# Attention scores from 32-row float32 products in place of bf16 stacks that go through DRAM

## The chip, the cores and the metric

The kernel runs on the 8 cores of one Trainium2 chip. Each core has four engines that compute and a sync engine: PE (TensorE, matrix products), DVE (VectorE), ACT (ScalarE), POOL (GpSimd) and SP, whose queue issues DMAs. Each engine works through its own queue in order, and the engines wait for each other at semaphores. The metric is the device time in microseconds of the slowest core.

## The reference, cut to what matters

A batch of 32 sequences with 128 tokens of 128 features goes through gated cross-attention with 16 heads of 8 features, and then through a gated feed-forward part with 16 experts, of which each token head takes two. The change touches the attention alone:

```python
q = split_heads(layernorm(x) @ Wq.T + bq)      # 16 heads of dk = 8
k = split_heads(ctx @ Wk.T + bk)
v = split_heads(ctx @ Wv.T + bv)
scores = einsum('bhqd,bhkd->bhqk', q, k) / sqrt(dk)
scores = where(mask == 0, -1e9, scores)
probs = softmax(scores)
out = (einsum('bhqk,bhkd->bhqd', probs, v) merged) @ Wo.T + bo
x = x + tanh(g_xattn) * out
x = x + tanh(g_ffn) * ffn(layernorm(x))        # top 2 of 16 experts per head
```

## The kernel before

Each core has four sequences, in two halves of two (`N` = 256 tokens). The work has two parts. The attention part fills the first 50 us or so, the expert part the rest. In the expert part 32 units are worked off: a first product (L1144), a Gelu on ACT (L926) and a second product (L1159). What has to be ready before it starts is `first_stacks` (L1118), the first stacked rows of the feed-forward input of half 0.

The attention part, for each sequence b and each quad i of four heads:

- `peaks(b, i)` on PE (L971 and L990): a mask product and one bf16 product of queries set apart by quad (`q_quads`) with keys set apart by head (`k_diag`) give approximate scores, and `peak(b, i)` on DVE (L497) takes their row maxima. The maximum only has to be near the true one, since it cancels in the softmax.
- `max_turn(b)` (L999) transposes the maxima, `shift(b)` on ACT (L831) negates them into `neg_m`, and a DMA on SP (`shift_rows`, L285) puts them as a row into `q_stk`.
- `shifted(b, i)` (L971 with mask_kb, and L1019) makes the scores proper, transposed, with the maximum subtracted. Here q and k are each split into three bf16 parts, and six products of parts are stacked as 48 rows for each head. To stack them the parts go to DRAM and come back: `k_store` and `q_store` (L267, L262), `load_stack` (L275). The other rows are a row of ones against the negated maxima and padding, and the key stacks are zero where a head has no part (memsets L343 and L675).
- `exps(b, i)` on ACT (L842) takes the exponential of one PSUM bank of 512 columns.
- `values_sum(b)` and `weights_sum(b)` (L1028) sum the probabilities with and without the values in four column tiles of 32, and `denominator(b)` (L541) and `attended(b)` (L546) divide.

Once both sequences of half 0 are done, `attn_out(0)` (L1055) projects, `residual(0)` adds, a second layer norm follows (DVE, with `rstd` on POOL), then `x2_turn(0)`, `h_proj(0)` (L1067), `h_split` on ACT, `h_parts` and `low` on DVE, and `first_stacks` (L1118).

Beside this run the preparations of the expert weights. `w1` is split into bf16 parts by ACT (`w_off`, L881 and L893) and POOL (`w_left`, L407, and `w_stk`, L410). On POOL, `w_left` stands behind two additions of a bias to x (`residual_bias`, L397), which wait for `tbo`, an instruction of DVE (L716) that stands behind the last of the sixteen maxima.

The order on every engine is written out by hand, as a list of calls at the end of the PE block and through the DVE, ACT, POOL and SP blocks. Names in the rows are those of tensors, with trailing numbers left out: `w_rep` is also the storage of the key stacks, `sb_b` is pack_b, `w_left` and `w_off` belong to w1, `xT` and `hT` are reused by both parts (`hT` also holds the raw values).

Of the kernel before, what the change touches and what calls it, by code (L numbers as in the profile page):

```python
# [14 lines left out]
BF16 = mybir.dt.bfloat16  # L15
# [7 lines left out]
P = 128  # L23
# [14 lines left out]
QK_STACK = PRODUCTS * DK  # L38
# [17 lines left out]
EARLY_PEAKS = 2 * QUADS  # L56
WARM_UP = 7
# [9 lines left out]
C_BQ, C_BK, C_BM, C_B2, C_GX, C_GF, C_HEAD, C_W1A, C_W1B, C_HALF, C_E, COLS = 0, 1, 2, 3, 5, 6, 7, 11, 12, 13, 14, 16  # L67
# [13 lines left out]
def build(nc, x0, pack_a, pack_b, pack_c, pack_d, pack_e, mask_q, mask_k, w1, out):  # L81
    with ExitStack() as stack:
# [6 lines left out]
        q_scr, k_scr, h_scr = (nc.dram_tensor(f"{n}_scr", [HALVES, P, PRODUCTS, N], BF16, kind="Internal").ap() for n in "qkh")  # L89
# [77 lines left out]
        peak_bank, exp_bank = bank[0:2], bank[2:4]  # L167
        turn_bank, mix_bank = bank[4], bank[5]
        pv_bank = bank[6:8]
# [9 lines left out]
        k_zero = [sem(f"k_zero{g}") for g in range(HALVES)]  # L179
# [6 lines left out]
        k_ps, k_high, k_rest, k_mid, k_low = (sem(n) for n in ("k_ps", "k_high", "k_rest", "k_mid", "k_low"))  # L186
        diag_ready = [sem(f"diag_ready{g}") for g in range(HALVES)]
        xT_ps, xT_sb, q_ps, q_high, q_rest, q_mid, q_low = (sem(n) for n in ("xT_ps", "xT_sb", "q_ps", "q_high", "q_rest", "q_mid", "q_low"))
        k_scr_in, q_scr_in, h_scr_in = ([sem(f"{n}_scr_in{g}") for g in range(HALVES)] for n in "kqh")
        stacks_in, h_stk_in = ([sem(f"{n}{g}") for g in range(HALVES)] for n in ("stacks_in", "h_stk_in"))  # L190
        rep_ps, rep_read = sem("rep_ps"), sem("rep_read")
        shift_in = [sem(f"shift_in{b}") for b in range(SEQS)]
        v_ps, v_raw_ready, v_sb = sem("v_ps"), sem("v_raw_ready"), sem("v_sb")
        peak_ps, m_ready, mT_ps, neg_m_sb = (sem(n) for n in ("peak_ps", "m_ready", "mT_ps", "neg_m_sb"))
# [29 lines left out]
        def peak_psum(k):  # L224

            return bank[k % 3] if k < EARLY_PEAKS else peak_bank[k % 2]

        def den_psum(b):

            return peak_bank[0][:, 0:S] if b == SEQ - 1 else pv_bank[b % 2][:, S:2 * S]  # L230

# [5 lines left out]
        def _(sp):  # L237
            sp.dma_start(x0_sb[:, :], x0).then_inc(x0_in, 16)
            sp.dma_start(packs["b"][:, :], pack_b).then_inc(b_in, 16)
            sp.dma_start(mask_qi[:, :, :], mask_q).then_inc(mq_in, 16)  # L240
            sp.dma_start(packs["d"][:, :], pack_d).then_inc(d_in, 16)


            sp.wait_ge(warm_ready, 1)
            for s in range(2):
                last_rows = q_stk[s * ROWS + 1 + QK_STACK:(s + 1) * ROWS, :, :, :].rearrange("p g t n -> p (g t n)")
                pad = ROWS - 1 - QK_STACK
                sp.dma_start(last_rows.rearrange("p (r n) -> p r n", n=512),
                             warm[0:pad, :].unsqueeze(1).broadcast_to([pad, HALVES * PAIRS * N // 512, 512])).then_inc(stacks_in[0], 16)

            def k_ones(g):

                sp.wait_ge(ones_ready, 1)
                sp.wait_ge(k_zero[g], 2)
                for s in range(2):
                    sp.dma_start(k_stk[s * ROWS:s * ROWS + 1, s, g, :, :], ones[0:PAIRS, :]).then_inc(stacks_in[g], 16)

            def store_first(n, p, ready, part, scr, scr_in):

                sp.wait_ge(ready, n + 1)  # L260
                r, count = FIRST_PART.index(p), FIRST_PART.count(p)
                sp.dma_start(scr[n, :, r:r + count, :], part[:, n, p:p + 1, :].broadcast_to([P, count, N])).then_inc(scr_in[n], 16)  # L262

            def store_second(n, count, r, ready, part, scr, scr_in):

                sp.wait_ge(ready, n + 1)
                sp.dma_start(scr[n, :, r:r + count, :], part[:, n, 0:count, :]).then_inc(scr_in[n], 16)  # L267

            def load_stack(n, scr, scr_in, stk, stk_in):

                sp.wait_ge(scr_in[n], 48)
                for s in range(2):
                    src = bass.AP(scr.tensor, scr.offset + n * P * PRODUCTS * N + s * QK_STACK * N,
                                  [[N, QK_STACK], [2 * QK_STACK * N, PAIRS], [1, N]])
                    sp.dma_start(stk(s)[s * ROWS + 1:s * ROWS + 1 + QK_STACK, n, :, :], src).then_inc(stk_in[n], 16)  # L275

            def k_store(n, p):
                count = p + 1
                store_second(n, count, (5, 3, 0)[p], (k_high, k_mid, k_low)[p], k_part, k_scr, k_scr_in)

            def shift_rows(b):

                sp.wait_ge(neg_m_sb, b + 1)
                half, first = b // SEQ, (b % SEQ) * S
                sp.dma_start(q_stk[0:P:ROWS, half, :, first:first + S], neg_m[:, b, :]).then_inc(shift_in[b], 16)  # L285

            def q_store(n, p):
                store_first(n, p, (q_high, q_mid, q_low)[p], q_part, q_scr, q_scr_in)

            def qk_loads(n):  # L290
                load_stack(n, k_scr, k_scr_in, lambda s: k_stk[:, s, :, :, :], stacks_in)
                load_stack(n, q_scr, q_scr_in, lambda s: q_stk, stacks_in)

            k_ones(0)
# [45 lines left out]
        def _(pool):  # L340
# [46 lines left out]
            for g in range(HALVES):  # L387
                values(g)
# [994 lines left out]
```

## Time and profile before

| | us |
|---|---|
| runs of the kernel, median (lowest to highest of 2) | 110.46 (109.16 to 111.77) |
| the profiled execution, its own time | 110.03 |
| its span on the slowest core (core 2) | 108.1 |
| spans of the eight cores | 101.7 to 108.1 |
| busy on core 2: PE, DVE, ACT, POOL | 86.8, 67.8, 60.5, 43.9 |

The span runs from the first to the last instruction of a core in one execution; what lies around it is not seen in the trace. A row of the timeline has start and duration in us, the engine, the line, the operation and its operands, and in brackets the idle time ahead of it and what ended it. Rows of products join several instructions, and a float32 product counts as two. Duration of a product includes the way through the array, so products that follow each other overlap in the rows; in the chain of waits they do not.

### The profile page before, as it was taken

Reading aid. Unit: us, or ns where it says so; the run is one execution under the profiler, and the core shown is the slowest. Engines: PE = TensorE matmul, PEld = TensorE weight load, DVE = VectorE, ACT = ScalarE, POOL = GpSimd, SP = SyncE. Lnnn points to the kernel's source line nnn. Section 1 sums busy time; section 2 is a strip of 40 time slices with the busy share of each in tenths; the row PEclk is TensorE's granted clock in tenths of the full one; section 3 lists DMA queues with packets and bytes.
Section 4 is the critical chain, followed back from the end, with each engine's and each line's share of the span. In section 5 each row is a group of like instructions: output and inputs, shape, how many; then the busy total and the mean of one; then the engine's idle time right before and its main releaser. Section 6 shows DMA issues by size and latency. Waiting matters only on the chain.

```text
span 108.1 us, 2782 instructions; the slowest of 8 cores (101.7 to 108.1 us)
## 1 busy us (share of the span) xinstructions
PE 86.8 (80%) x908; PEld 47.8 (44%) x909; DVE 67.8 (63%) x145; ACT 60.5 (56%) x87; POOL 43.9 (41%) x56
## 2 busy tenths in 40 slices
PE   4749169869899119999949889948999889999990
PEld 1134025426459017678734335513544344555570
DVE  4048799896555301434788599972986965795352
ACT  0075414408726004694499967998378747777610
POOL 6834970004957400354003366700088982141300
PEclk9996555999999975599999999995799999999999
DMA  0979513964905891002230003141000000000003
GB/s 9 236 216 285 165 34 84 207 139 104 325 9 139 188 326 47 0 0 79 76 109 9 0 14 110 30 116 29 0 0 6 0 0 0 6 3 0 0 6 97
DMA packets 10906, 8.66 MB, mean 80 GB/s; under 512 B 780, under 2 KB 10124, under 8 KB 10764
## 3 DMA queue, kind: packets, MB, share of 16 engines
q1 hardware_dynamic: 10460, 7.75, 27.0%
q10 hardware_dynamic: 432, 0.73, 2.4%
q8 instruction: 8, 0.13, 0.5%
q14 instruction: 6, 0.05, 0.2%
HBM read 5.55 MB, written 2.62 MB: 76 GB/s over the span
## 4 chain that ended last, share of the span: by engine, by line
PE 56%; DMA 16%; issue 9%; ACT 7%; DVE 6%; SPq 2%; DVEq 1%; ACTq 0%
PE psum L1144 14%; PE psum L1159 14%; DMA q_stk<-neg_m 6%; DMA sb_b<-pack_b 5%; PE psum L971 5%; DMA k_scr<-k_part 4%; PE psum L1028 4%; PE psum L1019 3%; ACT hid L926 3%; PE psum L1108 3%; PE psum L961 2%; PE psum L950 2%; PE psum L1177 2%; ACT L926 2%; SPq L275 2%
## 5 line engine op out<-in xcount | busy, mean ns | idle before, releaser
L926 ACT ACTIVATE hid<-psum 128x1024 f32<-128x1024 f32 x32 | 32.5, 1023 | 9.3 <-PE psum L1144 8.5
L1144 PE MATMUL psum<-h_stk,w_stk 128*128 128x256 bf16 x128 | 20.2, 283 | 2.5 <-ACT hid L926 2.5
L1159 PE MATMUL psum<-hid,sb_e 128*32 128x256 f32 x256 | 20.8, 398 | 0.0
L1144 PEld LDWEIGHTS psum<-h_stk,w_stk 128*128 128x128 bf16 x128 | 10.2, 99 | 16.2 <-issue 15.3
L842 ACT ACTIVATE prob<-psum 128x512 f32<-128x512 f32 x16 | 9.2, 596 | 12.3 <-PE psum L1019 12.0
L497 DVE TENSOR_REDUCE m_sb<-psum 128x4 f32<-128x512 f32 x16 | 10.6, 689 | 3.3 <-PE psum L990 2.4
L434 POOL TENSOR_TENSOR w_rep<-w_rep 128x512 f32<-128x512 f32 x7 | 9.1, 1321 | 8.4 <-DVE w_rep L665 6.1
L1019 PE MATMUL psum<-q_stk,w_rep 128*128 128x128 bf16 x64 | 7.6, 253 | 4.8 <-DMA q_stk<-neg_m 4.8
L1019 PEld LDWEIGHTS psum<-q_stk,w_rep 128*128 128x128 bf16 x64 | 5.7, 113 | 7.9 <-issue 6.4
L357 POOL TENSOR_SCALAR ve<-mv 128x2 f32<-128x2 f32 x4 | 1.0, 248 | 19.7 <-DVE mv L562 16.4
L990 PE MATMUL psum<-k_diag,q_quads 128*128 128x512 bf16 x15 | 6.6, 443 | 2.5 <-DVE q_quads L518 2.5
L1159 PEld LDWEIGHTS psum<-hid,sb_e 128*32 128x32 f32 x256 | 5.3, 109 | 6.8 <-issue 6.1
L971 PE MATMUL psum<-mask_qb,identb 128*128 128x512 bf16 x16 | 7.1, 445 | 1.3 <-DVE m_sb L497 1.3
L647 DVE TENSOR_TENSOR w_rep<-psum,prob 128x512 f32<-128x512 f32 x8 | 5.5, 689 | 4.0 <-PE psum L1108 4.0
L971 PE MATMUL psum<-mask_kb,identb 128*128 128x512 bf16 x16 | 7.2, 452 | 0.3 <-ACT prob L842 0.3
L665 DVE SCALAR_TENSOR_TENSOR w_rep<-psum,sb_a,w_rep 128x512 f32<-128x512 f32 (+1 forms) x7 | 4.6, 672 | 3.3 <-PE psum L1159 3.2
L1108 PE MATMUL psum<-gT,repb 128*128 128x256 bf16 x32 | 6.5, 287 | 0.0
L641 DVE TENSOR_SCALAR prob<-psum,sb_a 128x512 f32<-128x512 f32 x8 | 6.0, 744 | 0.0
L364 POOL TENSOR_TENSOR k_part<-k_left,k_part 128x256 bf16<-128x256 f32 x2 | 1.3, 670 | 10.2 <-ACT k_part L822 10.2
L551 DVE SCALAR_TENSOR_TENSOR x<-psum,tgx,x 128x256 f32<-128x256 f32 x2 | 1.0, 484 | 6.8 <-PE psum L1055 6.8
L541 DVE RECIPROCAL rden<-psum 128x128 f32<-128x128 f32 x4 | 3.8, 953 | 2.2 <-PE psum L1028 2.2
L653 DVE COPY w_rep<-psum 128x512 f32<-128x512 f32 x6 | 4.1, 687 | 1.1 <-PE psum L1108 1.1
(134 smaller groups left out, 150.6 us busy)
## 6 DMA issues: line engine op xcount, KB each, us to landing
sb_e<-pack_e SPq DMA_DIRECT2D x1, 1032.0 KB, 8.4
w_rep<-k_scr SPq DMA_DIRECT2D x4, 192.0 KB
q_stk<-q_scr SPq DMA_DIRECT2D x4, 192.0 KB
w_raw<-w SPq DMA_DIRECT2D x1, 512.0 KB, 4.3
sb_d<-pack_d SPq DMA_DIRECT2D x1, 384.0 KB, 9.3
k_scr<-k_part SPq DMA_DIRECT2D x2, 192.0 KB, 3.3
q_scr<-q_part SPq DMA_DIRECT2D x2, 192.0 KB, 2.1
h_scr<-h_part SPq DMA_DIRECT2D x2, 192.0 KB, 2.1
```

Source lines behind the costliest of these rows:

```text
L434: nc.gpsimd.tensor_tensor(z[:, g, 0, f, :], z[:, g, 0, f, :], z[:, g, 1, f, :], ALU.add).then_inc(z_sum, 1)
L497: nc.vector.reduce_max(m_sb[:, b, :, 2 * i:2 * i + 2].rearrange("p s t -> p t s"), peak_psum(k)[:, :].rearrange("p (t s n) -> p t s n", s= ...
L641: nc.vector.tensor_scalar(held(k), pv_bank[k % 2][:, :], col(C_B2 + k % 2), None, ALU.add).then_inc(y_read, 1)
L647: nc.vector.tensor_tensor(gate_rows(z, k).rearrange("p f n -> p (f n)"), rep_bank(k)[:, :], held(k), ALU.mult).then_inc(rep_read, 1)
L842: nc.scalar.activation(prob[:, b % PROB_BUFS, i, :], exp_bank[k % 2][:, :], ACT.Exp, scale=float(DK) ** -0.5).then_inc(prob_sb, 1)
L926: nc.scalar.activation(hid[:, n % HID_BUFS, :], psum[:, slot:slot + 2, :].rearrange("p k n -> p (k n)"), ACT.Gelu).then_inc(hid_sb, 1)
L971: mm(dst[:, :], identb[:, :], mask_tile[:, b, :].unsqueeze(1).broadcast_to([P, IN_QUAD, S]), start=True, stop=False, skip_group_check=True)
L990: mm(peak_psum(k)[:, :], q_quads[:, g, i, first:first + S], k_diag[:, b, :, :].rearrange("p j n -> p (j n)"), start=False, stop=True, skip ...
L1019: last = mm(exp_bank[s][:, r * S:(r + 1) * S], k_stk[:, s, g, t, first:first + S], q_stk[:, g, t, first:first + S], start=False, stop=True ...
L1108: last = mm(rep_bank(k)[:, odd * N:(odd + 1) * N], repb[:, first:first + P], gT[:, g, pair, :], start=True, stop=True)
L1144: last = mm(bank[2 * (n % 2) + k // 2][:, k % 2 * N:(k % 2 + 1) * N], w1_stk[:, tile * P:(tile + 1) * P], h_stk[:, g, f, :], start=True, s ...
L1159: last = mm(pv_bank[k % 2][t * 32:(t + 1) * 32, n % 2 * N:(n % 2 + 1) * N], at["w2"][:, tile * 32:(tile + 1) * 32], hid[:, n % HID_BUFS, t ...
```

## The change

- q and k are kept once in bf16 (`q_bf`, `k_bf`, for the maxima) and once in float32 (`q_full`, `k_full`). The three-way split, the DRAM stores and reloads, `q_stk`, the key stacks and their memsets, and the four DMAs of negated maxima are gone.
- POOL sets the float32 queries apart by head, `queries_apart` into `q_diag`: eight products of 128x256.
- Scores of a sequence now lie in four PSUM banks, one for each quad: `score_masks(b)` (four mask products), `scores(b)` (four float32 products of 32 rows with 512 columns), `shifted(b)` (four bf16 products of 32 rows of ones with `shifts`, which subtract the maxima).
- `max_turn` transposes maxima that are spread over 128 rows, and DVE, no longer ACT, makes `shifts` from them.
- `exps` work on two banks, 1024 columns, so there are eight.
- `peaks` rotate over two banks throughout. Keys, queries and values of the projections get other banks; `values_sum` and `weights_sum` share one bank for all sequences.
- The input loads: pack_c and mask_k move from ACT's queue to SP's, and w1 and pack_e are issued directly behind them.
- Orders: `diagonal()` on DVE moves ahead of `identb` and `norm1(0)`; ACT loads its table with a product on `spare`; four more warm-up products follow `k_proj(0)`; `denominator(0)` and `attended(0)` move ahead of `peak(3, 1)`; the second `w_off` on ACT moves ahead of `exps(2, 0)`.

The order on PE from the last products for maxima to the projection, before (mask_qb is the mask of the maxima, mask_kb that of the scores, v_blk the values, sb_d holds the ones of the denominators):

```order
L971 MATMUL psum<-mask_qb,identb 128x512
L990 MATMUL psum<-k_diag,q_quads 128x512
L1028 MATMUL psum<-prob,v_blk 32x128 x16
L971 MATMUL psum<-mask_kb,identb 128x512
L1019 MATMUL psum<-q_stk,w_rep 128x128 x4
L999 MATMUL psum<-sb_b,m_sb 16x128
L1028 MATMUL psum<-prob,sb_d 32x128 x32
L1028 MATMUL psum<-prob,v_blk 32x128 x16
```

The same place after the change:

```order
L889 MATMUL psum<-mask_qb,identb 128x512
L906 MATMUL psum<-k_diag,q_quads 128x512
L938 MATMUL psum<-q_diag,k_full 128x512 x4
L957 MATMUL psum<-prob,v_blk 32x128 x16
L948 MATMUL psum<-shifts,ones 128x512 x4
L957 MATMUL psum<-prob,sb_d 32x128 x16
L915 MATMUL psum<-sb_b,m_sb 128x128
L889 MATMUL psum<-mask_kb,identb 128x512 x4
L938 MATMUL psum<-q_diag,k_full 128x512 x4
L981 MATMUL psum<-sb_d,attnT 128x128 x2
```

Sequence 0's values_sum and weights_sum have moved ahead of this place, and all four masks and scores of sequence 3 (the last L889 and L938) now stand ahead of attn_out(0) (L981).

On ACT the part of the exps, before:

```order
L842 ACTIVATE prob<-psum 128x512 x4
L881 ACTIVATE w_off<-w_raw,sb_a 128x1024
L831 ACTIVATE neg_m<-psum 16x128
L842 ACTIVATE prob<-psum 128x512 x5
L893 ACTIVATE w_off<-w_left,sb_a 128x1024
```

And after:

```order
L751 ACTIVATE prob<-psum 128x1024 x2
L796 ACTIVATE w_off<-w_raw,sb_a 128x1024
L751 ACTIVATE prob<-psum 128x1024 x2
L800 ACTIVATE w_off<-w_left,sb_a 128x1024
L751 ACTIVATE prob<-psum 128x1024 x3
```

The second w_off, which waits for POOL's w_left, stood behind all exps of sequence 2 and one of sequence 3; now it stands ahead of the first exps of sequence 2.

The core of the diff:

```diff
-            for p in range(3):
-                k_store(0, p)
-            for p in range(3):
-                q_store(0, p)
-            qk_loads(0)
-            shift_rows(0)
...
+            def queries_apart(g):
+
+                pool.wait_ge(q_all, g + 1)
+                for j in range(IN_QUAD):
+                    nc.gpsimd.tensor_scalar(q_diag[:, g * SEQ:(g + 1) * SEQ, j, :], q_full[:, g, :].rearrange("p (b n) -> p b n", n=S),
+                                            col(C_HEAD + j), None, ALU.mult).then_inc(q_diag_ready, 1)
...
+            def shift(b):
+
+                dve.wait_ge(mT_ps, b + 1)
+                nc.vector.tensor_tensor(shifts[:, b, :, :], turn_bank[:, 0:S].unsqueeze(1).broadcast_to([P, IN_QUAD, S]),
+                                        cols[:, C_NEG:C_NEG + IN_QUAD].unsqueeze(2).broadcast_to([P, IN_QUAD, S]),
+                                        ALU.mult).then_inc(shifts_ready, 1)
...
             peak(3, 0)
+            denominator(0)
+            attended(0)
+            shift(2)
             peak(3, 1)
             peak(3, 2)
             peak(3, 3)
...
+            exps(1, 0)
+            exps(1, 1)
             act.wait_ge(w1_left_ready, 1)
             nc.scalar.activation(w1_off[:, :], w1_left[:, :], ACT.Copy, scale=col(C_W1B)).then_inc(w1_off_ready, 1)
...
+            exps(2, 0)
+            exps(2, 1)
...
+            def scores(b):
+
+                g, first = b // SEQ, (b % SEQ) * S
+                if b % SEQ == 0:
+                    pe.wait_ge(q_diag_ready, IN_QUAD * (g + 1))
+                for i in range(QUADS):
+                    rows = slice(32 * i, 32 * (i + 1))
+                    mm(score_bank[i], k_full[rows, g, first:first + S], q_diag[rows, b, :, :].rearrange("p j n -> p (j n)"),
+                       start=False, stop=False, skip_group_check=True)
+
+            def shifted(b):
+
+                pe.wait_ge(shifts_ready, b + 1)
+                if b == 0:
+                    pe.wait_ge(ones_ready, 1)
+                for i in range(QUADS):
+                    rows = slice(32 * i, 32 * (i + 1))
+                    last = mm(score_bank[i], ones[rows, 0:S], shifts[rows, b, :, :].rearrange("p j n -> p (j n)"),
                               start=False, stop=True, skip_group_check=True)
+                    if i % 2 == 1:
+                        last.then_inc(e_ps, 1)
```

## Rows read from the trace of the kernel before

**Rows 1.** Spans of the cores, from the first to the last instruction.

```profile
core 1: 102.0 us, clock 0.965
core 2: 108.1 us, clock 0.903
...
core 5: 104.4 us, clock 0.951
```

**Rows 2.** The chain of waits of core 2: start us, us, what.

```profile
33.67 6.46 DMA q_stk<-neg_m
...
41.70 0.96 PE psum L1055 x4
42.66 0.43 PE psum L971
...
46.21 1.02 PE psum L1028 x32
...
48.47 0.51 PE psum L1067 x2
...
51.65 0.83 PE psum L1118 x6
...
57.17 0.57 PE psum L1159 x8
```

**Rows 3.** Timeline of PE, core 2.

```profile
40.26 0.58 PE L1019 MATMUL psum<-q_stk,w_rep 128*128 128x128 bf16 x4 [4.79 <-DMA q_stk<-neg_m]
```

**Rows 4.** Timeline of DVE, core 2.

```profile
11.52 3.20 DVE L518 COPY q_quads<-q_part 32x256 bf16<-32x256 bf16 x4 [1.06 <-ACT q_part L818]
...
15.66 0.68 DVE L497 TENSOR_REDUCE m_sb<-psum 128x4 f32<-128x512 f32 x1
...
20.76 0.96 DVE L518 COPY q_quads<-q_part 32x256 bf16<-32x256 bf16 x4
...
31.57 0.28 DVE L716 TENSOR_SCALAR tbo<-sb_d,tgx 128x128 f32<-128x128 f32 x1
```

**Rows 5.** Timeline of POOL, core 2.

```profile
11.60 1.84 POOL L343 MEMSET w_rep<- 128x1024 f32 x2
13.53 2.03 POOL L373 TENSOR_SCALAR mask_kb<-mask_ki 128x512 bf16<-128x512 int32 x1
...
26.43 1.42 POOL L384 TENSOR_TENSOR v_blk<-hT,sb_d 128x256 f32<-128x256 f32 x2
...
32.06 0.74 POOL L397 TENSOR_TENSOR x<-x_sb,tbo 128x256 f32<-128x256 f32 x1 [0.97 <-DVE tbo L716]
...
34.12 2.13 POOL L407 TENSOR_TENSOR w_left<-w_raw,w_off 128x1024 f32<-128x1024 f32 x1 [0.63 <-ACT w_off L881]
```

**Rows 6.** Timelines of core 1, DVE and PE.

```profile
29.91 0.28 DVE L716 TENSOR_SCALAR tbo<-sb_d,tgx 128x128 f32<-128x128 f32 x1
...
45.46 0.72 PE L1118 MATMUL psum<-h_part,pickb 128*96 128x256 bf16 x5
```

**Rows 7.** Timelines of core 5, DVE and PE.

```profile
30.78 0.28 DVE L716 TENSOR_SCALAR tbo<-sb_d,tgx 128x128 f32<-128x128 f32 x1
...
48.82 0.83 PE L1118 MATMUL psum<-h_part,pickb 128*96 128x256 bf16 x6
```

**Rows 8.** The page's clock row of core 2: 40 slices of 2.7 us, tenths.

```profile
PEclk9996555999999975599999999995799999999999
```

**Rows 9.** Groups of core 2 up to 60 us, by form.

```profile
L926 ACT ACTIVATE hid<-psum 128x1024 f32<-128x1024 f32 x5 | 4.9, 1023 | 0.2
...
L541 DVE RECIPROCAL rden<-psum 128x128 f32<-128x128 f32 x4 | 3.8, 953 | 2.2 <-PE psum L1028 2.2
...
L893 ACT ACTIVATE w_off<-w_left,sb_a 128x1024 bf16<-128x1024 f32 x1 | 1.1, 1139 | 0.0
...
L546 DVE TENSOR_TENSOR attnT<-psum,rden 128x128 f32<-128x128 f32 x4 | 1.1, 276 | 0.4 <-DVE rden L541 0.3
```

More of the change, by code:

```diff
@@ L240, in _ @@
             sp.dma_start(mask_qi[:, :, :], mask_q).then_inc(mq_in, 16)
+            sp.dma_start(packs["c"][:, :], pack_c).then_inc(c_in, 16)
+            sp.dma_start(mask_ki[:, :, :], mask_k).then_inc(mk_in, 16)
             sp.dma_start(packs["d"][:, :], pack_d).then_inc(d_in, 16)
[L244 to L262, printed above, removed]
@@ L517, in quads_apart @@
                     rows = slice(32 * i, 32 * (i + 1))
[L518 to L524 removed]
+                    nc.vector.tensor_copy(q_quads[rows, g, i, :], q_bf[rows, g, :]).then_inc(quads_ready[g], 1)
             def low(g, part, left, mid_ready, done):
@@ L716, in _ @@
             nc.vector.tensor_scalar(tbo[:, :], at["bo"], tgx[:, 0:1], None, ALU.mult).then_inc(tb_ready, 1)
-            denominator(0)
-            attended(0)
+            shift(3)
             denominator(1)
@@ L724, in _ @@
             ln2(0)
+            denominator(2)
+            attended(2)
             dve.wait_ge(e_in, 16)
@@ L811, in _, with with_bias @@
             act.dma_start(packs["a"][:, :], pack_a).then_inc(a_in, 16)
-            act.dma_start(packs["c"][:, :], pack_c).then_inc(c_in, 16)
-            act.dma_start(mask_ki[:, :, :], mask_k).then_inc(mk_in, 16)
-            def high(g, source, ready, bias, part, done):
+            def with_bias(g, dst, source, ready, bias, done):
                 act.wait_ge(ready, g + 1)
-                nc.scalar.activation(part[:, g, 0, :], source[:, 0:N], ACT.Identity, bias=col(bias)).then_inc(done, 1)
@@ L820, in middle @@
[L820 to L822 removed]
+                nc.scalar.activation(dst, source[:, 0:N], ACT.Identity, bias=col(bias)).then_inc(done, 1)
             def x_copy(g):
                 act.wait_ge(xT_ps, g + 1)
[L826 to L831 removed]
+                nc.scalar.copy(xT[:, g, :], heads_bank[:, 0:N]).then_inc(xT_sb, 1)
@@ new lines, in exps @@
+            def exps(b, h):
+                act.wait_ge(e_ps, PIECES * b + h + 1)
+                if h == 0 and b >= PROB_BUFS:
+                    act.wait_ge(pv_ps, b - PROB_BUFS + 1)
+                    act.wait_ge(den_ps, b - PROB_BUFS + 1)
+                nc.scalar.activation(prob[:, b % PROB_BUFS, 2 * h:2 * h + 2, :].rearrange("p i n -> p (i n)"),
+                                     psum[:, 2 * h:2 * h + 2, :].rearrange("p i n -> p (i n)"), ACT.Exp, scale=float(DK) ** -0.5).then_inc(prob_sb, 1)
@@ L844, in _ @@
+            act.wait_ge(warm_ready, 1)
+            nc.scalar.activation(spare[:, :], warm[:, 0:1], ACT.Tanh)
             act.wait_ge(a_in, 16)
@@ L1206, in _ @@
             k_proj(0)
+            for _ in range(WARM_ON):
+                mm(peak_bank[0], warm[:, 0:P], warm[:, :], start=True, stop=True)
+            x_turn(0)
+            q_proj(0)
             v_proj(0)
-            x_turn(0)
             k_proj(1)
-            q_proj(0)
             peaks(0, 0)
@@ L1214, in _ @@
             peaks(0, 2)
+            q_proj(1)
             peaks(0, 3)
-            q_proj(1)
+            v_proj(1)
             peaks(1, 0)
@@ L1327 @@
     cols[:, C_HALF], cols[:, C_E] = -0.5, np.e
+    for j in range(IN_QUAD):
+        cols[j::32, C_NEG + j] = -1.0
     ones_h = np.zeros((P, 4, 32), np.float32)
```

344 lines of the change are left out of this document (128 added, 216 removed).

## The prediction

> **What bounds the kernel now.** I read the spans of the cores first [rows 1]: the reader is to see that the cores, which do the same work on different data, end between 101.7 and 108.1 us, so whatever differs between them lies on the path. The table of times puts the profiled execution at 110.03 us for a slowest span of 108.1, so 1.9 us lie around the span; the median of the runs shown is 110.46, and I work from 110.03 and its core 2.
>
> Next the chain of waits [rows 2] gives the landmark for all sums: first_stacks, the L1118 products that open the expert part, start at 51.65 on core 2. From there to the end are 108.1 - 51.65 = 56.5 us; core 1 has 102.0 - 45.46 = 56.5 and core 5 104.4 - 48.82 = 55.6 [rows 1, 6, 7]. So the expert part costs the same everywhere and the change touches no loop in it; what counts is when L1118 starts. The second landmark is tbo on DVE (L716), the instruction behind the sixteenth maximum: 31.57 on core 2, 29.91 on core 1, 30.78 on core 5 [rows 4, 6, 7]. From tbo to L1118 core 1 needs 15.55 us, core 5 18.0, core 2 20.1. The chain shows why: on core 2 a DMA of the negated maxima, queued behind the other reloads on SP, holds PE for 4.79 us [rows 2, 3], and after that idle time the clock row shows half speed (1.2 GHz) until about 48 us [rows 8]. Take the round trip away and the part between the landmarks should fall to the engines' own work.
>
> **Up to the sixteenth maximum.** The four copies into q_quads take 3.20 us the first time and 0.96 the second [rows 4]; the first time two memsets of the key stacks and the mask product run on POOL [rows 5]. Both memsets go. The Trainium skill, SBUF — State Buffer, "Who interferes with whom", says that a VectorE copy in a two-port mode and a GpSimd instruction block each other for a whole instruction; these rows agree, and by it mask_kb (2.03 us), which stays, could still meet the copies. From rows alone I take back 2.24 at best and, with mask_kb in the way of two copies, 1.3. q_proj(0) no longer stands behind k_proj(1): a 256-column float32 product is 0.51 in the chain at 2.4 GHz [rows 2], about 0.9 at half clock, so the first copy starts 0.9 earlier. x_turn(0) stays where it is, as the k_diag products now stand ahead of norm1(0). The first maximum, at 15.66 before, comes at about 13.4.
>
> From there PE sets the pace. A 512-column bf16 product is 0.43 in the chain at 1.2 GHz [rows 2], so 0.22 at 2.4. Up to the last peaks PE now has 31 such products (6.7), x_turn, q_proj, v_proj of half 1 (1.9), three sets of four score masks (2.6), four turns with their gaps (0.5), scores twice, shifted twice, and values_sum and weights_sum of sequence 0 (1.02 each [rows 2]). Scores are four 32-row float32 products of 512 columns. One alone is twice 0.43 (0.51 less the drain, for 256 columns), 0.86. Four in turn are 3.4; four at once 0.86 plus a drain. No row has row tiles. The nearest are the 32-column tiles of L1159: four products in eight passes take 0.57, against 0.51 for one full product of the same 256 columns [rows 2], so column tiles run together. I take 1.0 for scores and, in the same way, 0.35 for shifted; the bounds are 0.96 and 3.6, and 0.3 and 0.9. The sum is 6.7 + 1.9 + 2.6 + 0.5 + 2.0 + 0.7 + 2.0 = 16.4. Half clock at the start adds 1.3: before, the clock row has it from about 9 to 19 us [rows 8]; I let it end at 14, since PE's queue has no such gap as before the first q_quads copy. Waits add about 1.2: denominator(0), attended(0) and shift(2) (0.95 and 0.28 [rows 9], and about 0.7, the price of a maximum over as many elements [rows 4]) now stand on DVE ahead of peak(3,1). Starting at 12.4 with the first product, peaks(3,3) ends at 31.3, its maximum at 32.0, and tbo follows. So tbo is not earlier than before (31.57): what the start gains, values_sum(0), weights_sum(0) and the float32 scores take.
>
> **From tbo to L1118.** ACT now waits for w1_left ahead of exps(2,0), where it was behind exps(3,0). POOL forms w1_left only after the two residual_bias adds, and these wait for tbo: 0.28 for tbo, then on POOL 32.06 to 36.25 before, of which 0.63 was a wait for w_off that is now long done, so 3.6 [rows 4, 5], then w1_off 1.14 and two exps at the price of the 128x1024 activation, 1.02 each [rows 9]. That is 32.0 + 0.3 + 3.7 + 1.2 + 2.1 = 39.3. Without that wait exps(2,0) could start when shifted(2) is done, about 33.7; this stall is 3.5 us and takes the place of the DMA wait. Behind it in PE's queue stand score_masks(3), scores(3) and attn_out(0). The last two masks and scores(3) take 0.5 + 1.0, so attn_out(0) starts at 40.8 (41.70 before, [rows 2]). Then: attn_out 0.7, residual, statistics, rstd and norm as before 3.3 together, x2_turn at 44.8, the copy, exps(3,1) ahead of h_split on ACT (1.02, partly beside h_proj), h_split, h_parts and low 2.2: L1118 at 48.9. The chain from tbo is 16.9 us against 15.55, 18.0 and 20.1. PE stands idle for about 3.4 us in the stall; on core 2 the 4.79 us of idle time were followed by half clock [rows 3, 8]. If the clock falls here too, masks, scores(3) and attn_out cost 0.5 + 0.9 + 0.5 more; if not, nothing. With 3.4 us nearer to 4.79 than to none I take 1.3 of the 1.9 for the slowest core: L1118 at 50.2, span 50.2 + 56.5 = 106.7, time 106.7 + 1.9 = 108.6.
>
> What costs nothing: q_diag on POOL, eight products of 128x256. Bounds from the mask product (2.03 for 512 columns) and from v_blk (0.71 for 256 [rows 5]) are 0.7 to 1.0 each; the first four are done by 17.2, scores(0) asks at 19; the second four by 22, scores(2) asks at 31. If mask_kb came 2 us later they would hold scores(0) by that much less 1.9. The input loads all go out from SP in the first 5 us; w1 and pack_e come earlier than their users, and pack_c, now behind mask_q, reaches stats(1) within a microsecond of its old time. The shift by VectorE replaces ACT's copy and a DMA of its row; exps over two banks are eight at 1.02 in place of sixteen, and ACT waits anyway.
>
> A rule weighed: the Trainium skill, TensorE: Matmul & The Clock Gate, "Part 3: Packing small matmuls", gives 3.07 times for four 32-row tiles, which makes scores 1.1 us and changes nothing; the same section has products start and end strictly in their order. This is the mechanism of the first rival's lower end.
>
> **Rivals.** (1) The row tiles do not overlap. Float32 products go in two passes (x2 for L1067 in the chain, [rows 2]), and if a tile's second pass must end before the next tile's can start, only neighbours overlap: five passes of 0.43, 2.15 for scores. Two scores before tbo and scores(3) behind the stall add 3 x 1.15 = 3.5, and the half clock 1.5 more on every core: 113.6. If all run in turn, scores cost 2.5 more each and shifted 0.5 twice, 8.5 in all: 117.1. It decides once scores cost over 2 us. For it: no row shows row tiles, and each has a 128-column float32 weight to load. Against: L1159's eight passes in 0.57. (2) The stall is not met in full, or the first half runs ahead: PE is busier from 9 us on than before, the clock may not fall at all, and a core like core 1, with tbo at 29.9, shows what a good start gives. With tbo at 30.0 on all cores and 16.9 behind it, L1118 is at 46.9 and the time 46.9 + 56.5 + 1.9 = 105.3. For it: the first maximum comes 2.3 us earlier, and with full clock from 9 us on the 1.3 above go too. Against: 2 us more PE work stand ahead of tbo. (3) The change does not remove the wait but hides it: if exps(2,0) waits for w1_left wherever the maxima end, undoing only the DMAs is worth nothing on a fast core (core 1 had L1118 at 45.46), and only the slow cores gain. That is inside the forecast.
>
> **How the numbers follow.** Forecast 0.46 (own range 107 to 111), rival 1 0.22, rival 2 0.32. The range is 104.3 to 114.0: it leaves out the all-in-turn end and a little below rival 2. A measurement of this kernel tells about 2% from no change, that is 108.3 and 112.7 around 110.46. Faster by over 2%: 0.30 of rival 2 and 0.13 of the forecast's lower part, 0.43. Slower: rival 1 less its share within 2%, 0.19. Same: 0.38.
>
> **What would show it.** Right: a wait of ACT at w1_off (L800) of 3 us or more that POOL w1_left ends; PE idle ahead of the score masks of sequence 3; scores groups of four with starts within 0.1 us and a whole of about 1.0; q_quads copies at about 1 to 2 us; tbo near 32; L1118 within 1 us on all cores. Wrong: scores over 2 us (rival 1); tbo below 30.5 (rival 2); a tail from L1118 that is not 55.6 to 57.

## The result and the profile after

| | before | changed |
|---|---|---|
| median time, us | 109.89 (10 runs, 108.25 to 112.69) | 114.38 (11 runs, 114.19 to 116.28) |
| profiled execution, us | 110.03 | 114.38 |
| slowest span, us | 108.1 (core 2) | 112.5 (core 5) |
| spans of the cores, us | 101.7 to 108.1 | 110.3 to 112.5 |

Some executions of either kernel ran in a slower state of the chip; the medians here take in all executions, the ratios, here and below, the fast ones alone. The ratio is 1.049, with an interval of 1.045 to 1.054: the change makes the kernel 5.4 us slower by the ratio, 4.5 by the medians. The forecast of 108.6 missed with its sign, and the time lies 0.4 us outside the range. The wait for the maxima is gone, and the spread over the cores with it (2.2 us where it was 6.4): every core now has the same, longer way. The landmarks are the same as before, under new line numbers: tbo is L636, the second w_off L800, attn_out L981, norm L409, x2_turn L864 and first_stacks L1044.

The clock row of the page of the changed kernel, core 5, with slices of 2.8 us. It answers to [rows 8]:

```profile
PEclk9999999999999976995579999999999999999999
```

Half clock at the start is gone. There are two dips in its place, one at 39 to 45 us and one at 51 to 59.

Against the kernel before, tbo comes 2.8 us later on the slowest cores (34.34 against 31.57), and 1.4 later in the middle of the eight (32.9 against 31.5). From tbo to first_stacks all cores now need 21.7 to 22.3 us, where they needed 15.5 to 20.1. So most cores lose behind tbo, and the slowest ones lose on both sides of it.

The timeline of DVE and POOL of core 5, around tbo and around the second norm: start, duration, engine, line, operation, and in brackets the idle time ahead of it and what ended it:

```profile
13.94 1.29 DVE L419 TENSOR_REDUCE m_sb<-psum 128x4 f32<-128x512 f32 x2
...
34.34 0.28 DVE L636 TENSOR_SCALAR tbo<-sb_d,tgx 128x128 f32<-128x128 f32 x1
...
48.03 2.62 DVE L409 TENSOR_SCALAR xn<-x,mv,rs 128x128 f32<-128x128 f32 x2 [1.44 <-POOL rs L277]
...
34.82 0.73 POOL L317 TENSOR_TENSOR x<-x_sb,tbo 128x256 f32<-128x256 f32 x1 [10.44 <-DVE tbo L636]
35.51 0.73 POOL L317 TENSOR_TENSOR x<-sb_c,tbo 128x256 f32<-128x256 f32 x1
36.19 2.13 POOL L327 TENSOR_TENSOR w_left<-w_raw,w_off 128x1024 f32<-128x1024 f32 x1
...
47.20 0.72 POOL L277 TENSOR_TENSOR rs<-ve,sb_a 128x2 f32<-128x2 f32 x1
47.89 2.12 POOL L330 TENSOR_TENSOR w_stk<-w_left,w_off 128x1024 bf16<-128x1024 f32 x1
```

Two things are to be seen. w_left is ready only at 38.3, 4.0 us behind tbo, which is the distance that the prediction had. And the two instructions of the norm take 2.62 us in place of 0.60, because w_stk started on POOL 0.14 us ahead of them: 47.89 + 2.12 is 50.01, and the norm ends at 50.65, that is, it does its 0.6 us of work after POOL's instruction is over. All eight cores show 2.61 or 2.62 here.

ACT of core 5, the second w_off and the exps behind it:

```profile
38.41 1.15 ACT L800 ACTIVATE w_off<-w_left,sb_a 128x1024 bf16<-128x1024 f32 x1 [7.26 <-POOL w_left L327]
39.47 1.92 ACT L751 ACTIVATE prob<-psum 128x1024 f32<-128x1024 f32 x2
```

PE of core 5. It answers to [rows 2, 3, 7]:

```profile
33.55 1.14 PE L938 MATMUL psum<-q_diag,k_full 32*128 32x512 f32 x8
...
35.63 0.40 PE L948 MATMUL psum<-shifts,ones 32*128 32x512 bf16 x4
...
40.62 1.93 PE L889 MATMUL psum<-mask_kb,identb 128*128 128x512 bf16 x4 [3.32 <-ACT prob L751]
42.48 1.94 PE L938 MATMUL psum<-q_diag,k_full 32*128 32x512 f32 x8
44.35 0.71 PE L981 MATMUL psum<-sb_d,attnT 128*128 128x128 f32 x4
...
50.90 0.62 PE L864 MATMUL psum<-sb_b,xn 128*128 128x128 f32 x2 [3.63 <-DVE xn L409]
52.24 1.19 PE L993 MATMUL psum<-xT,sb_d 128*128 128x256 f32 x2 [0.72 <-ACT xT L811]
53.36 1.94 PE L957 MATMUL psum<-prob,v_blk 128*32 128x128 f32 x32
55.22 1.22 PE L1001 MATMUL psum<-sb_e,hT 128*128 128x128 f32 x4
56.24 1.49 PE L1044 MATMUL psum<-h_part,pickb 128*96 128x256 bf16 x6
```

shifted(2) is done at 36.0, but ACT takes exps(2,0) up at 39.47, behind w_off: a stall of 3.4 us. PE is idle twice, 3.32 us behind that stall and 3.63 us behind the slow norm. After each the same instructions take nearly twice as long: scores 1.94 against 1.14, values_sum 1.94 against the 1.08 that it has elsewhere. The windows of core 5 show the granted clock in the fourth number (stretch, us, PE busy, clock):

```profile
40.00:42.00 2.00, 1.38 (x4) 0.68 0.00 0
42.00:44.00 2.00, 2.00 (x10) 0.50 0.00 0
...
46.00:50.00 4.00, 1.27 (x48) 1.00 0.03 6
50.00:52.00 2.00, 0.62 (x2) 0.74 0.00 0
52.00:54.00 2.00, 1.76 (x15) 0.50 0.00 0
54.00:56.00 2.00, 2.00 (x29) 0.50 0.33 98
```

0.50 is the level of 1.2 GHz. From first_stacks to the end are 112.5 - 56.24 = 56.3 us, as before.

Against the forecast, core 5:

| stretch | forecast | measured | difference |
|---|---|---|---|
| start to tbo | 32.0 | 34.34 | +2.3 |
| tbo to attn_out(0) | 8.8 | 10.01 | +1.2 |
| attn_out(0) to x2_turn | 4.0 | 6.55 | +2.55 |
| x2_turn to first_stacks | 4.1 | 5.34 | +1.2 |
| allowed for one fall of the clock | 1.3 | in the rows above | -1.3 |
| first_stacks at | 50.2 | 56.24 | +6.0 |

With the tail 0.2 shorter, that is 108.6 + 6.0 - 0.2 = 114.4.

### The profile page after: what moved, and what is told of

Its sections match the earlier page's. It is cut to its first block, busy times and chain, and to the rows that moved or that the text cites. A ratio compares the mean times of both kernels' runs of the same rounds, so it can differ in the third digit from the quotient of the medians.

```text
span 112.5 us, 2676 instructions; the slowest of 8 cores (110.3 to 112.5 us)
## 1 busy us (share of the span) xinstructions
PE 90.7 (81%) x897; PEld 46.0 (41%) x897; DVE 68.4 (61%) x143; ACT 58.9 (52%) x76; POOL 46.2 (41%) x59
## 4 chain that ended last, share of the span: by engine, by line
PE 57%; issue 14%; DVE 10%; ACT 8%; DMA 4%; POOL 3%; DVEq 1%; ACTq 0%; POOLq 0%
PE psum L1086 13%; PE psum L1069 13%; PE psum L957 4%; PE psum L889 4%; DMA sb_a<-pack_a 4%; ACT hid L840 3%; PE psum L1034 3%; PE psum L938 3%; DVE m_sb L419 2%; POOL w_left L327 2%; ACT prob L751 2%; PE psum L859 2%; PE psum L864 2%; PE psum L993 2%; PE psum L876 2%
## 5 line engine op out<-in xcount | busy, mean ns | idle before, releaser
L1069 PE MATMUL psum<-h_stk,w_stk 128*128 128x256 bf16 x128 | 19.3, 275 | 2.5 <-ACT hid L840 2.5
L751 ACT ACTIVATE prob<-psum 128x1024 f32<-128x1024 f32 x8 | 7.9, 1021 | 12.9 <-PE psum L948 12.9
L889 PE MATMUL psum<-mask_kb,identb 128*128 128x512 bf16 x16 | 5.2, 431 | 3.7 <-ACT prob L751 3.6
L889 PE MATMUL psum<-mask_qb,identb 128*128 128x512 bf16 x16 | 6.3, 396 | 1.6 <-DVE m_sb L419 1.5
L293 POOL TENSOR_SCALAR q_diag<-q_full,sb_a 128x256 f32<-128x256 f32 x8 | 7.3, 926 | 0.1
L906 PE MATMUL psum<-k_diag,q_quads 128*128 128x512 bf16 x16 | 6.1, 381 | 0.0
L864 PE MATMUL psum<-sb_b,xn 128*128 128x128 f32 x8 | 2.1, 351 | 4.7 <-DVE xn L409 4.7
L938 PE MATMUL psum<-q_diag,k_full 32*128 32x512 f32 x32 | 5.4, 746 | 0.0
L957 PE MATMUL psum<-prob,v_blk 128*32 128x128 f32 x128 | 5.2, 312 | 0.0
L317 POOL TENSOR_TENSOR x<-x_sb,tbo 128x256 f32<-128x256 f32 x1 | 0.7, 732 | 10.4 <-DVE tbo L636 10.4
```

Source lines behind the costliest of these rows:

```text
L293: nc.gpsimd.tensor_scalar(q_diag[:, g * SEQ:(g + 1) * SEQ, j, :], q_full[:, g, :].rearrange("p (b n) -> p b n", n=S), col(C_HEAD + j), Non ...
L751: nc.scalar.activation(prob[:, b % PROB_BUFS, 2 * h:2 * h + 2, :].rearrange("p i n -> p (i n)"), psum[:, 2 * h:2 * h + 2, :].rearrange("p ...
L889: mm(dst[:, :], identb[:, :], mask_tile[:, b, :].unsqueeze(1).broadcast_to([P, IN_QUAD, S]), start=True, stop=False, skip_group_check=True)
L906: mm(peak_bank[k % 2], q_quads[:, g, i, first:first + S], k_diag[:, b, :, :].rearrange("p j n -> p (j n)"), start=False, stop=True, skip_g ...
L938: mm(score_bank[i], k_full[rows, g, first:first + S], q_diag[rows, b, :, :].rearrange("p j n -> p (j n)"), start=False, stop=False, skip_g ...
L957: last = mm(dst[c * 32:(c + 1) * 32, :], factor(c, j), prob[:, b % PROB_BUFS, c, j * S:(j + 1) * S], start=(j == 0), stop=(j == IN_QUAD - 1))
```

## The experiments

The theory behind them: four costs on the way from tbo to first_stacks, namely the stall at w_off, the meeting of w_stk and the norm, and the clock after each of the two gaps on PE. The rival: the cost lies ahead of tbo, in the float32 scores or the new order of the start. The first four experiments ran on one chip, where the kernel before had a median of 109.75 us (7 runs), the last four on another, at 110.10 (16 runs). Ratios are against the kernel before on the same chip, formed as above; they put it at about 109.3 us on the one and 108.5 on the other, where it is 109.0 in the result. The changed kernel was not run again on these chips, so differences from its 114.38 are good to about half a microsecond only.

**1. The second w_off back behind exps(3,0).**

```diff
-            act.wait_ge(w1_left_ready, 1)
-            nc.scalar.activation(w1_off[:, :], w1_left[:, :], ACT.Copy, scale=col(C_W1B)).then_inc(w1_off_ready, 1)
...
             exps(2, 0)
             exps(2, 1)
             exps(3, 0)
+            act.wait_ge(w1_left_ready, 1)
+            nc.scalar.activation(w1_off[:, :], w1_left[:, :], ACT.Copy, scale=col(C_W1B)).then_inc(w1_off_ready, 1)
```

> The kernel after the change, with one thing undone: the second w_off of ACT, and its wait for POOL's w_left, stands behind exps(3, 0) again, as before the change. Theory A (the 4.5 us come from this wait, from what it does to PE's clock, and from w_stk meeting the norm on DVE): exps(2, 0) starts when shifted(2) is done, near 36.0 instead of 39.5; attn_out(0) near 39.7 instead of 44.35; the clock stays full; x2_turn near 44 to 46, the later if w_stk still meets the norm; L1118 at 48 to 50 and the time 106 to 108.5 against 114.4. Theory B (the float32 scores and the later maxima, tbo at 34.3 instead of 31.6, set the time, and what is saved at the wait is lost elsewhere): 112 or more.

Measured 109.35 us (4 runs), ratio 1.001 (0.991 to 1.011): 5.0 below the changed kernel, and less than hoped for. The first gap on PE is gone and attn_out(0) starts at 38.72 on core 0. But the norm still takes 2.61. The timelines of DVE, POOL, ACT and PE of this kernel, core 0:

```profile
42.40 2.61 DVE L409 TENSOR_SCALAR xn<-x,mv,rs 128x128 f32<-128x128 f32 x2 [1.43 <-POOL rs L277]
...
42.26 2.12 POOL L330 TENSOR_TENSOR w_stk<-w_left,w_off 128x1024 bf16<-128x1024 f32 x1
...
40.88 1.14 ACT L809 ACTIVATE w_off<-w_left,sb_a 128x1024 bf16<-128x1024 f32 x1
...
45.27 0.66 PE L864 MATMUL psum<-sb_b,xn 128*128 128x128 f32 x2 [3.63 <-DVE xn L409]
46.65 1.19 PE L993 MATMUL psum<-xT,sb_d 128*128 128x256 f32 x2 [0.71 <-ACT xT L811]
```

In the old place w_off ends at 42.02, and POOL has formed rs only at 42.29, so that w_stk still goes out right behind rs. In the kernel before it was otherwise; DVE and POOL of its core 2:

```profile
45.62 0.60 DVE L489 TENSOR_SCALAR xn<-x,mv,rs 128x128 f32<-128x128 f32 x2 [1.43 <-POOL rs L359]
...
47.28 2.13 POOL L410 TENSOR_TENSOR w_stk<-w_left,w_off 128x1024 bf16<-128x1024 f32 x1 [1.78 <-ACT w_off L893]
```

There w_stk waited 1.78 us more for w_off, and the norm was over by then; on the eight cores this wait is 1.15 to 2.58 us. That wait was a cover which no line of the program asks for, and with exps(3,0) no longer late it is gone even with w_off in its old place.

**2. w_stk waits for the norm.**

```diff
             pool.wait_ge(w1_off_ready, 2)
+            pool.wait_ge(x2n_ready, 1)
             nc.gpsimd.tensor_tensor(w1_stk[:, :], w1_left[:, :], w1_off[:, :], ALU.add).then_inc(w1_ready, 1)
```

> The kernel after the change, with w_stk on POOL held until the second norm of half 0 is done. The wait of ACT stays. Theory A: the two products of the norm, 2.62 us together with w_stk beside them, take 0.60 again; x2_turn comes 2.0 earlier (48.9 for 50.9 on core 5), PE's idle time ahead of it is 1.6 instead of 3.6, so the clock stays full and the stretch from x2_turn to L1118 takes 4.1 instead of 5.3; time 111.2. If the norm is slow for another reason, nothing moves: 114.4.

Measured 111.42 us (4 runs), ratio 1.019 (1.009 to 1.029): 3.0 below the changed kernel. DVE, POOL and PE of this kernel, core 0 (its lines from L331 on are one higher than in the changed kernel):

```profile
47.04 0.60 DVE L410 TENSOR_SCALAR xn<-x,mv,rs 128x128 f32<-128x128 f32 x2 [1.43 <-POOL rs L277]
...
47.79 2.12 POOL L331 TENSOR_TENSOR w_stk<-w_left,w_off 128x1024 bf16<-128x1024 f32 x1 [0.85 <-DVE xn L410]
...
47.97 0.41 PE L865 MATMUL psum<-sb_b,xn 128*128 128x128 f32 x2 [1.24 <-DVE xn L410]
49.09 0.67 PE L994 MATMUL psum<-xT,sb_d 128*128 128x256 f32 x2 [0.71 <-ACT xT L812]
```

The norm is back at 0.60 on every core. On core 0, one of the two slowest, the clock stays full behind a gap of 1.24 us, and from x2_turn to first_stacks are 4.43 us in place of 5.34: that is the rest of the 3.0. It is not so everywhere. On cores 1, 2, 3 and 7 the gap is 1.61 or 1.62 us, and the granted clock falls to 0.50 some 2 us after x2_turn; on cores 4 to 6, with 1.39 to 1.61, it holds. Nothing but the time at which POOL starts was changed, so the meeting of the two instructions is the cause of the 2.62.

**3. PE kept busy in both gaps**, with products of zeros into a bank that nobody reads at that time.

```diff
             max_turn(3)
+            for _ in range(14):
+                mm(mix_bank, warm[:, 0:P], warm[:, :], start=True, stop=True)
             score_masks(3)
...
             weights_sum(2)
+            for _ in range(15):
+                mm(mix_bank, warm[:, 0:P], warm[:, :], start=True, stop=True)
             x2_turn(0)
```

> The kernel after the change, with 14 products of zeros of 128x512 ahead of score_masks(3) and 15 ahead of x2_turn(0), 3.0 and 3.2 us at full clock, which fill PE's two idle times. Theory A, its part on the clock: full clock in both stretches; masks and scores(3) take 1.3 less, the stretch from x2_turn to L1118 1.2 less, time 111.9. If the clock is not what makes these stretches long, or falls all the same, 114.4 or a little more.

Measured 111.94 us (4 runs), ratio 1.028 (1.010 to 1.046): 2.4 below the changed kernel. The windows of core 5 of this kernel; all eight cores read 1.00 here:

```profile
36.00:40.00 4.00, 3.53 (x16) 1.00 0.01 2
40.00:44.00 4.00, 3.85 (x66) 1.00 0.02 4
44.00:48.00 4.00, 4.00 (x41) 1.00 0.01 2
48.00:52.00 4.00, 2.63 (x41) 1.00 0.08 26
```

The stall and the slow norm (2.62) are still there. Full clock gives back 1.2 us between w_off and attn_out(0) (4.71 us on core 5, where it was 5.94) and 0.9 between x2_turn and first_stacks (4.44, where it was 5.34). From tbo to first_stacks all cores need 19.8 us, where they needed 21.7 to 22.3. So the clock costs about 2.1 us in the two stretches together. The 2.4 of the medians agrees, but its interval is wide: one of the four executions, the profiled one, took 113.44, because its core 5 needs 59.0 us behind first_stacks, which nothing here explains.

**4. w_left and w_stk ahead of the tbo adds on POOL.** w_off stays where the change put it.

```diff
-            pool.wait_ge(tb_ready, 1)
-            for g in range(HALVES):
-                residual_bias(g, x2[:, g, :], x_of[g], tbo, xn_ready, xb_ready)
-
             pool.wait_ge(w1_off_ready, 1)
             nc.gpsimd.tensor_tensor(w1_left[:, :], w1_raw[:, :], w1_off[:, :], ALU.add).then_inc(w1_left_ready, 1)
-            rstd(0, mv2, ve2, rs2, ln2_mv, ln2_ve, ln2_rs)
             pool.wait_ge(w1_off_ready, 2)
             nc.gpsimd.tensor_tensor(w1_stk[:, :], w1_left[:, :], w1_off[:, :], ALU.add).then_inc(w1_ready, 1)
+
+            pool.wait_ge(tb_ready, 1)
+            for g in range(HALVES):
+                residual_bias(g, x2[:, g, :], x_of[g], tbo, xn_ready, xb_ready)
+            rstd(0, mv2, ve2, rs2, ln2_mv, ln2_ve, ln2_rs)
```

> The kernel after the change, with w_left and w_stk on POOL moved ahead of the two residual_bias adds that wait for tbo; ACT's order stays. Theory A: w_left is done near 28, ACT's second w_off follows exps(1, 1) at 31, w_stk is over by 34.5 and so meets no norm; attn_out(0) near 39.7, x2_turn near 44, L1118 near 48, time 106.3. Theory B: 112 or more, as tbo is no earlier than in the kernel after the change.

Measured 107.87 us (5 runs), ratio 0.986 (0.974 to 0.997): one order on POOL takes away stall and meeting, 6.5 us of the changed kernel's time. ACT and DVE of this kernel, core 5:

```profile
31.10 1.15 ACT L800 ACTIVATE w_off<-w_left,sb_a 128x1024 bf16<-128x1024 f32 x1
...
43.96 0.79 DVE L409 TENSOR_SCALAR xn<-x,mv,rs 128x128 f32<-128x128 f32 x2 [1.43 <-POOL rs L277]
```

The cast of repb (0.61) now stands behind rs, and the norm beside it takes 0.79. It is 1.6 above the 106.3 that was expected; a part of this is the clock, which still falls on six of the eight cores after gaps of 1.81 to 1.91 us. PE of core 2:

```profile
43.63 0.41 PE L864 MATMUL psum<-sb_b,xn 128*128 128x128 f32 x2 [1.87 <-DVE xn L409]
44.76 1.19 PE L993 MATMUL psum<-xT,sb_d 128*128 128x256 f32 x2 [0.71 <-ACT xT L811]
```

On core 5, with a gap of 1.90, the same L993 took 0.67. What decides between the two is open.

**5. Experiments 1 and 2 together.**

```diff
+            pool.wait_ge(x2n_ready, 1)
...
             exps(3, 0)
+            act.wait_ge(w1_left_ready, 1)
+            nc.scalar.activation(w1_off[:, :], w1_left[:, :], ACT.Copy, scale=col(C_W1B)).then_inc(w1_off_ready, 1)
```

> Both edits of e1 and e2 in one kernel: ACT's second w_off behind exps(3, 0), and w_stk on POOL held until the second norm of half 0 is done. In e1 the wait of ACT was gone, but the norm still took 2.61 us beside w_stk and PE stood idle 3.6 us ahead of x2_turn. If that collision and the clock after it are what e1 kept, x2_turn comes 2.0 earlier and the stretch behind it is at full clock on most cores: L1118 near 47.4 instead of 50.6 and the time 106.4. If PE's own work sets the end by now, 108 to 109.

Measured 107.71 us (9 runs), ratio 0.989 (0.984 to 0.994). PE of this kernel, core 0:

```profile
39.66 0.71 PE L982 MATMUL psum<-sb_d,attnT 128*128 128x128 f32 x4
...
44.20 0.41 PE L865 MATMUL psum<-sb_b,xn 128*128 128x128 f32 x2 [1.61 <-DVE xn L410]
...
48.63 0.83 PE L1045 MATMUL psum<-h_part,pickb 128*96 128x256 bf16 x6 [0.56 <-DVE h_part L452]
```

By another way it arrives where experiment 4 did. Alone the two edits gave 5.0 and 3.0, together 6.7. In the traces they add up: from tbo to first_stacks the changed kernel needs 21.7 to 22.3 us, experiment 1 17.0 to 17.6, experiment 2 19.3 to 19.7 and this kernel 14.5 to 15.2. What is missing in the whole time lies elsewhere: tbo comes as late as 34.1 on cores 0 and 7, and the part behind first_stacks takes up to 57.5 us, where the changed kernel has at most 56.8. This is the change without its two side effects, and as a whole it is 1 % faster than the kernel before: less than the waits cost that came with it.

**6. Experiment 4, with the k_diag products behind norm1(0) again.**

```diff
             stats(0, x_of[0], bn1, mv1, ln1_bn, ln1_mv)
-            diagonal()
...
             norm1(0)
+            diagonal()
```

> e4 (w_left and w_stk early) with the four k_diag products on DVE behind norm1(0) again. They take 0.87 us and stand ahead of identb, which in the kernel after the change waits for nothing else. If the norm is what the start hangs on, x_turn(0), q_proj(0) and all maxima come 0.7 to 0.9 earlier, and the time is 107.1 against 107.9 for e4. If pack_b lands only then, or PE makes up for it later, 107.9.

Measured 107.67 us (4 runs), ratio 0.990 (0.983 to 0.997), against 0.986 (0.974 to 0.997) of experiment 4. The two can't be told apart. The edit did start norm1(0) earlier on most cores; the rest of the start took that back or hid it. Why the first maximum comes late on some cores stays open: they are cores 5 and 6 in the changed kernel, core 7 here, and cores 0 and 7 in experiment 5.

**7. Experiment 4, with the scores as bf16 products.** It leaves out the float32 accuracy of the scores: q_diag is rounded to bf16 and k_bf stands in for k_full.

```diff
-        q_diag = sb("q_diag", [P, SEQS, IN_QUAD, S])
+        q_diag = sb("q_diag", [P, SEQS, IN_QUAD, S], BF16)
...
-                    mm(score_bank[i], k_full[rows, g, first:first + S], q_diag[rows, b, :, :].rearrange("p j n -> p (j n)"),
+                    mm(score_bank[i], k_bf[rows, g, first:first + S], q_diag[rows, b, :, :].rearrange("p j n -> p (j n)"),
```

> e4 with the scores as bf16 products (q_diag and keys in bf16), which leaves out the float32 accuracy of the scores. Four 32-row bf16 products should take 0.35 us instead of 1.07, so 0.7 less for each sequence. Theory B of the batch before, in its weaker form (the float32 scores are part of what makes tbo later than before the change): three of the four stand ahead of attn_out(0), so up to 2.1 less, time 105.8. If DVE's maxima and waits set the pace there, 107 to 107.9.

Measured 105.29 us (4 runs), ratio 0.971 (0.964 to 0.978). That is 2.6 us below experiment 4 as they stand, but this ran on another chip; by the ratios (0.971 against 0.986) it is 1.6, and against experiment 6, on the same chip, 2.4. PE of this kernel, core 0:

```profile
31.78 0.38 PE L906 MATMUL psum<-k_diag,q_quads 128*128 128x512 bf16 x1
32.09 0.40 PE L938 MATMUL psum<-q_diag,k_bf 32*128 32x512 bf16 x4
```

Each set of scores takes 0.7 us less, and all four sets stand ahead of attn_out(0), which makes 2.9. The traces show how much of it lies on the path. From the first maximum to tbo all cores need 19.5 to 19.9 us, where experiment 4 has 20.2 to 20.7, and from tbo to attn_out(0) 4.6, where it has 5.9: 0.8 and 1.3, together 2.1. The rest is hidden behind other waits. This is the rival's share, and it is no small one: the float32 products cost about as much as the two falls of the clock. Only 0.8 of it lies ahead of tbo.

**8. Everything that the profiles suggested, with float32 scores.** On top of experiment 4: the cast of repb early, k_diag as in 6, and these places in the orders:

```diff
-            shift(2)
             peak(3, 1)
             peak(3, 2)
+            shift(2)
             peak(3, 3)
...
-            denominator(2)
-            attended(2)
...
             nc.vector.tensor_copy(pickb[:, :], at["pick"]).then_inc(pick_ready, 1)
+            denominator(2)
+            attended(2)
...
             exps(3, 0)
+            exps(3, 1)
             act.wait_ge(x2T_ps, 1)
             nc.scalar.copy(x2T[:, 0, :], turn_bank[:, 0:N]).then_inc(x2T_sb, 1)
-            exps(3, 1)
...
+            max_turn(3)
             shifted(2)
             weights_sum(1)
-            max_turn(3)
+            attn_out(0)
             score_masks(3)
             scores(3)
-            attn_out(0)
             shifted(3)
             values_sum(2)
-            weights_sum(2)
             x2_turn(0)
+            weights_sum(2)
```

> A version meant to beat both. w_left, w_stk and the cast of rep early on POOL; k_diag behind norm1(0); shift(2) behind peak(3, 2); max_turn(3) ahead of shifted(2) and attn_out(0) ahead of score_masks(3) on PE; exps(3, 1) ahead of the copy of x2T; weights_sum(2) behind x2_turn(0), and denominator(2), attended(2) behind pickb. Against e4: start 0.8, tbo and what follows 0.6, attn_out(0) 1.2, the norm 0.2, exps(3, 1) 0.4: L1118 3.2 earlier, time 104.7. If attn_out(0) is held by PE's own queue rather than by attended(1), 106.

Measured 104.95 us (6 runs), ratio 0.966 (0.961 to 0.971): faster than both kernels. PE of this kernel, core 1, the slowest:

```profile
36.65 0.68 PE L981 MATMUL psum<-sb_d,attnT 128*128 128x128 f32 x4 [1.82 <-DVE attnT L468]
37.17 1.03 PE L889 MATMUL psum<-mask_kb,identb 128*128 128x512 bf16 x4
38.13 1.14 PE L938 MATMUL psum<-q_diag,k_full 32*128 32x512 f32 x8
...
41.17 0.41 PE L864 MATMUL psum<-sb_b,xn 128*128 128x128 f32 x2 [0.67 <-DVE xn L409]
...
45.87 0.83 PE L1044 MATMUL psum<-h_part,pickb 128*96 128x256 bf16 x6
```

attn_out(0) no longer waits for sequence 3, the masks and scores(3) fill the time of the norm, and the gaps are 1.82 and 0.67. Up to first_stacks the clock holds on seven cores. On core 7 it fell to 0.50 at attn_out(0), behind a gap of 1.81 that the others have too, and first_stacks starts at 46.4 there, at 45.2 to 45.9 on the others. Which of its edits gives how much was not taken apart.

## Why the prediction was wrong, point by point

- **The step that failed: "residual, statistics, rstd and norm as before 3.3 together".** It took the norm at its old price. The change moves the second w_off ahead of exps(2,0), so w_stk on POOL no longer waits for it and goes out right behind rs, that is at the moment when rs also lets the norm start. The prediction followed w_off forward, to ACT's queue and to PE behind it, and did not ask who else had been held back by it and would now come earlier. Price: 2.0 us directly (2.62 against 0.60), shown by experiment 2. It had itself weighed the rule of the Trainium skill that makes such meetings possible (SBUF — State Buffer, "Who interferes with whom"), but only for the q_quads copies. By that rule a VectorE tensor_scalar can enter a two-port mode, whoever issues first has the shared ports for its whole instruction, and the other waits in full; the trace of the changed kernel agrees, as the norm ends 0.64 us after w_stk does. Experiment 4 agrees less: there the cast starts 0.15 us ahead of the norm and ends at 44.42, and the norm ends 0.33 us after it, sooner than two instructions of 0.60 us together could if both had waited in full.
- **The same step without the meeting was 0.5 short.** From attn_out(0) to x2_turn experiment 5 has 44.20 - 39.66 = 4.5 us on core 0, where the sum had 4.0; from x2_turn to first_stacks it has 4.4 at full clock, against 4.1. The kernel before shows the first of these already: core 1, at full clock, goes from attn_out(0) at 36.13 to x2_turn at 40.61, which is 4.5.
- **"I take 1.3 of the 1.9".** One fall of the clock was foreseen. The slow norm made a second gap of 3.63 us on PE, and the clock fell there too. The two cost about 2.1 (experiment 3).
- **tbo at 32.0.** Measured 32.25 to 34.47, in the middle 32.9, and 34.34 on the slowest core: 0.9 or 2.3 short. The work was sized right: counted from start to start, PE's products on core 5 from the first mask to the last peaks come to 15.9 us, against 16.4. The half clock of the start, 1.3, did not come. The term that was mis-sized is the waits. From the first mask at 12.91 to scores(2), which follow the last peaks at 33.55, are 20.6 us, so 4.7 of them are waits and the way through the array at each wait, where the sum had 1.2. The longest one is the 0.96 ahead of the last peaks, where denominator(0), attended(0) and shift(2) stand on DVE. The first maximum came at 13.94 against 13.4. Nor did the cores come within 1 us of each other at first_stacks, as forecast: they start it at 54.1 to 56.2. The first mask, and the windows of PE of core 5, changed kernel (stretch, us, PE busy, clock); the clock is full throughout, and the busy time includes the way through the array:

```profile
12.91 0.63 PE L889 MATMUL psum<-mask_qb,identb 128*128 128x512 bf16 x1
...
12.00:20.00 8.00, 7.18 (x32) 1.00 0.23 80
20.00:27.00 7.00, 6.30 (x36) 1.00 0.02 6
27.00:34.00 7.00, 6.04 (x89) 1.00 0.00 0
```

- **The stall was right.** w_off at 38.41 on core 5 is 4.07 us behind tbo, and the sum had 4.0; the stall is 3.4 us, and it had 3.5. Experiments 1 and 4 show that it is on the path.
- **Rival 1 is refuted.** Scores take 1.07 in the chain at full clock (1.14 with the drain) and shifted 0.33 to 0.40, where the sum had 1.0 and 0.35: row tiles of 32 rows do run at once. But that they are cheap for float32 does not make them free; experiment 7 puts about 2.1 us on them.
- **Rival 2 did not come**: no core has tbo below 32.2. Its lead at the start is there (the first maximum of core 2 comes at 12.41, and came at 15.66 [rows 4]), and the added work on PE eats it, as its "against" said.
- **The tail was right**: 56.3 against 56.5.
- **The range** ended at 114.0. Nothing in it stood for a second engine pair in each other's way, and the case "slower" rested on rival 1 alone, a mechanism that did not occur.

## What to carry to other kernels

When an instruction is moved forward, follow both who waits for its new place and who was held back by its old one: what is set free may start just where it hurts another engine. An instruction of 2 us on POOL right behind a hand-over to DVE is such a case; give it a place where DVE waits anyway. And a gap on PE costs its own length and can bring the slow clock behind it, so two gaps (3.32 and 3.63 us here) can cost more than the one DMA wait (4.79) that they replace.

## What the runs showed of the hardware that was not expected

- A norm of two 128x128 float32 tensor_scalar instructions on DVE takes 0.60 us alone, 0.79 beside a 0.61 us cast on POOL, and 2.62 when a 2.12 us tensor_tensor on POOL has started 0.14 us before it.
- After gaps on PE of 3.32 and 3.63 us the granted clock read 0.50 for some 3 to 7 us. After 1.24 us it stayed at 1.00 (experiment 2, core 0). In between, the length of the gap does not decide: after 1.61 or 1.62 us it fell on four cores in experiment 2 and on two in experiment 5 and held on the others, after 1.81 to 1.91 us it fell on six in experiment 4 and on one in experiment 8. The full clock at the start, where the kernel before had half, was not expected either.
- Four float32 row tiles of 32x512 go through in 1.07 us at 2.4 GHz, and four bf16 ones in 0.40, drain included, where one full 128x128 product of 512 columns shows 0.38 just ahead of them (experiment 7). From start to start it is 0.32 for the four against 0.22 for the one: four small products cost half as much again as one.
